# A batch's modulation row, and the first batch's queries, issued by ScalarE in place of SyncE

### What is the reference?

```python
mod = (silu(c) @ wmod).reshape(16, 6, 1, 128)
sa, ca, ga, sb, cb, gb = ...                       # ga, gb kept away from zero
h = layernorm(x) * (1 + ca) + sa
x = x + ga * attention(h)                          # latent projections, 16 heads of 8 + 4 (rotary), causal
h = layernorm(x) * (1 + cb) + sb
x = x + gb * moe(h)                                # rmsnorm, router over 8 experts, top 2, gated FFN 128-352-128
```

### What was edited?

`load_bc` moves from SP's list into ACT's: behind `squares` and ahead of the third exponential of a step, for all 16 batches. It waits for the same `h2_ready` count, for `wog_ready` of two batches before, and for batch 0 for the row's landing in DRAM. `queries_out` of batch 0 (three writes) goes to ACT, right behind its `cont`; the four reads that stack them go to ACT too, behind the values of batch 0. They have semaphores of their own (`q_out0`, `stq_first`), and the waits that count queries take these for batch 0. All other keys and queries stay on SP, in the same order.

```diff
             def emit(i, pre, front, vproj, attn, back, norm, route):
                 g, f, v, a, r, u, q = batches(i)
                 if vproj:
-                    stack(kdram, stk, stk_in, "k_out", v)
-                    stack(qdram, stq, stq_in, "q_out", v)
+                    stack(sp, kdram, stk, stk_in[par(v)], (s["k_out"], 3 * DMA * (v + 1)), v)
+                    if v > 0:
+                        stack(sp, qdram, stq, stq_in[par(v)], queries_written(v), v)
                 if front:
-                    keys_out(f)
-                if attn and a < B - 1:
-                    load_bc(a)
-                if front:
-                    queries_out(f)
+                    keys_out(sp, f)
+                    if f > 0:
+                        queries_out(sp, f)
...
             for b in range(3):
                 load(b)
-            load_bc(B - 1)
...
         @block.scalar
...
+            def load_bc(a):
+
+                if a == 0:
+                    apart(act)
+                    act.wait_ge(s["modrow_out"], DMA)
+                need(act, s["h2_ready"], a - 1)
+                need(act, s["wog_ready"], a - 1)
+                src = modrow[col(a), 0:3 * D].to_broadcast([P, 3 * D])
+                act.dma_start(bc[:, par(a), :], src).then_inc(bc_in[par(a)], DMA)
...
+                if f == 0:
+                    act.wait_ge(s["cont_ready"], 1)
+                    act.wait_ge(s["rope_ready"], 1)
+                    queries_out(act, f)
                 if route:
                     odds(q)
                 if norm:
                     squares(u)
+                if attn:
+                    load_bc(a)
                 if attn:
                     exps(a, 2)
...
+                if v == 0:
+                    stack(act, qdram, stq, s["stq_first"], queries_written(v), v)
                 if norm:
                     normed_in(u, FA)
```

More of the change, by code:

```diff
@@ L203, in adaln_kernel @@
             oh_ready tot_ready dif_ready ex_ready rank_done pos_ready bank_free pd_ready w_ready
-            den_ready q_out k_out dest_ready c0_ready id_ready scat0 scat1""".split()
+            den_ready q_out q_out0 stq_first k_out dest_ready c0_ready id_ready scat0 scat1""".split()
         s = {n: sem(n) for n in names}
@@ L312, in expert_registers, with queries_written, queries_arrived, section @@
             return load, expert
+        def queries_written(f):
+            return (s["q_out0"], 3 * DMA) if f == 0 else (s["q_out"], 3 * DMA * f)
+        def queries_arrived(a):
+            if a == 0:
+                return s["stq_first"], DMA * RG
+            return stq_in[par(a)], (half(a) + par(a)) * (DMA * RG)
+        def section(dram, f, first, rows):
+            return dram[par(f)][first:first + rows].rearrange("r i j n -> (r i j) n")
+        def keys_out(eng, f):
+            need(eng, s["cont_ready"], f + 1)
+            need(eng, stk_in[par(f)], half(f) * (DMA * RG))
+            eng.dma_start(section(kdram, f, 0, DH), cont[:, par(f), 1, :]).then_inc(s["k_out"], DMA)
+            need(eng, s["rope_ready"], f + 1)
+            for c in range(2):
+                rows = kdram[par(f)][DH + 2 * DR * c:DH + 2 * DR * (c + 1)].rearrange("r i j n -> r (i j) n")
+                src = rope[H * DR + DR * c:H * DR + DR * c + 2 * DR, par(f), c:c + 1, :]
+                eng.dma_start(rows, src.to_broadcast([2 * DR, H, S])).then_inc(s["k_out"], DMA)
+        def queries_out(eng, f):
+            if f >= 2:
+                need(eng, *queries_arrived(f - 2))
+            eng.dma_start(section(qdram, f, 0, DH), cont[:, par(f), 0, :]).then_inc(s["q_out" if f else "q_out0"], DMA)
+            for n in range(2):
+                rows = section(qdram, f, DH + 2 * DR * n, 2 * DR).rearrange("(c p) n -> p c n", c=2)
+                eng.dma_start(rows, rope[0:H * DR, par(f), :, :]).then_inc(s["q_out" if f else "q_out0"], DMA)
+        def stack(eng, dram, dst, arrived, written, f):
+            eng.wait_ge(*written)
+            need(eng, s["sc_done"], NQ * f - NQ)
+            for i in range(RG):
+                eng.dma_start(dst[GROUP * i:GROUP * i + ROWS, par(f), :, :], dram[par(f)][:, i])\
+                   .then_inc(arrived, DMA)
         block = ctx.enter_context(nc.Block())
@@ L331, in _ @@
             sp.dma_start(queue[DUMMY * P:(DUMMY + 1) * P, :], cst[:, C_PAD:C_PAD + PAYW]).then_inc(s["dummy_out"], DMA)
[L332 to L368, removed]
             def emit(i, pre, front, vproj, attn, back, norm, route):
@@ L473, in scores @@
                 if j == 0:
-                    need(pe, stq_in[par(a)], (half(a) + 1) * (DMA * RG))
+                    need(pe, *queries_arrived(a))
                     need(pe, stk_in[par(a)], (half(a) + 1) * (DMA * RG))
@@ L807, in emit @@
                     need(act, s["cont_done"], f + 1)
-                    need(act, s["q_out"], 3 * DMA * (f - 1))
+                    if f >= 2:
+                        need(act, *queries_written(f - 2))
                     need(act, s["k_out"], 3 * DMA * (f - 1))
@@ L1177, in emit @@
                     need(dve, s["rope_done"], f + 1)
-                    need(dve, s["q_out"], 3 * DMA * (f - 1))
+                    if f >= 2:
+                        need(dve, *queries_written(f - 2))
                     need(dve, s["k_out"], 3 * DMA * (f - 1))
```

### What does the profiler show before the change?

The page is one execution under the profiler, slowest core; times in us unless marked ns, Lnnn a source line. Parts: engine busy times, 40 slices in busy tenths (PEclk is TensorE's granted clock), DMA queues, the critical chain, the costliest instruction groups (busy, mean ns, idle before and its releaser), DMA issues.

```text
span 440.0 us, 12051 instructions
## 1 busy us (share of the span) xinstructions
PE 356.0 (81%) x3935; PEld 294.8 (67%) x3935; DVE 304.6 (69%) x1013; ACT 267.6 (61%) x464; POOL 237.5 (54%) x309
## 2 busy tenths in 40 slices
PE   3718889999998987989873998979999999998000
PEld 1415567766666764766552898979999999998000
DVE  2414899999889786899792886665555555554293
ACT  2225789998888885888673666635666656663000
POOL 3010243887677665687664377776444444444263
PEclk9976999999999997999896899989999999999555
DMA  8365665666666665666695212233462122210593
GB/s 265 89 142 143 159 156 141 155 159 149 174 167 169 163 148 125 167 160 172 159 337 177 71 57 61 80 90 99 84 125 78 57 60 67 58 39 31 157 303 114
DMA packets 56029, 58.36 MB, mean 133 GB/s; under 512 B 7167, under 2 KB 50176, under 8 KB 55712
## 3 DMA queue, kind: packets, MB, share of 16 engines
q1 hardware_dynamic: 51648, 49.09, 44.0%
q0 software_dynamic: 4320, 8.50, 5.5%
HBM read 33.76 MB, written 24.26 MB: 132 GB/s over the span
## 4 chain that ended last, share of the span: by engine, by line
PE 37%; SPq 34%; DMA 17%; DVE 4%; issue 4%; POOL 2%; ACT 0%; POOLq 0%; ACTq 0%; DVEq 0%
PE SC L650 21%; PE OB L662 10%; SPq L357 9%; DMA qdram<-rope 9%; SPq L337 7%; SPq L367 7%; SPq L352 5%; DMA dn<-down 4%; SPq L360 3%; DVE pt L1315 2%; PE FA L566 2%; DMA kdram<-rope 2%; DMA wm<-wmod 1%; SPq L347 1%; DMA pt<-ydram 1%
## 5 line engine op out<-in xcount | busy, mean ns | idle before, releaser
L718 ACT ACTIVATE pt<-SC 128x1536 f32<-128x1536 f32 x64 | 92.8, 1451 | 34.5 <-PE SC L480 34.5
L650 PE MATMUL SC<-xTs,wgu 128*128 128x128 f32 x852 | 108.6, 278 | 0.0
L1438 POOL DMA_INDIRECT ydram<-ysb,xb x71 | 69.4, 978 | 66.3 <-DVE ysb L1225 57.6
L650 PEld LDWEIGHTS SC<-xTs,wgu 128*128 128x128 f32 x852 | 102.2, 195 | 0.2 <-issue 0.2
L1403 POOL DMA_INDIRECT queue<-pl,dest x64 | 77.1, 1204 | 24.6 <-POOL pl L1393 12.4
L946 DVE SCALAR_TENSOR_TENSOR pt<-pt,cst 128x1024 f32<-128x1024 f32 x64 | 77.8, 1216 | 13.9 <-ACT pt L718 13.7
L480 PE MATMUL SC<-stq,stk 24*128 24x256 f32 (+1 forms) x1024 | 63.0, 362 | 25.8 <-DMA stq<-qdram 21.0
L480 PEld LDWEIGHTS SC<-stq,stk 24*128 24x128 f32 x1024 | 48.6, 194 | 41.0 <-DMA stq<-qdram 23.7
L787 ACT ACTIVATE sg<-SC 128x384 f32<-128x384 f32 x71 | 34.8, 491 | 58.9 <-PE SC L650 58.6
L779 ACT ACTIVATE wgu<-gu,ws 128x704 f32 x71 | 62.6, 882 | 7.0 <-issue 6.9
L662 PE MATMUL OB<-dn,hidT 128*128 x426 | 60.3, 279 | 3.1 <-DVE ysb L1225 3.1
(11 more groups left out here) (155 smaller groups left out, 517.6 us busy)
## 6 DMA issues: line engine op xcount, KB each, us to landing
stk<-kdram SPq DMA_DIRECT2D x64, 96.0 KB
stq<-qdram SPq DMA_DIRECT2D x64, 96.0 KB
xb<-queue SPq DMA_DIRECT2D x71, 65.5 KB, 2.0
kdram<-rope SPq DMA_DIRECT2D x32, 128.0 KB
qdram<-rope SPq DMA_DIRECT2D x32, 128.0 KB, 3.0
pt<-ydram SPq DMA_DIRECT2D x16, 256.0 KB, 5.1
bc<-modrow SPq DMA_DIRECT2D x16, 192.0 KB
gu<-gup SPq DMA_DIRECT2D x1, 2816.0 KB, 12.8
```

The lines of the kernel that those rows point to most:

```text
L650: last = mm(GUB[b % 2][:, n, c * P:(c + 1) * P], wgu[:, b % 2, n, c * P:(c + 1) * P], xTs[:, b % DEEP, :], start=True, stop=True)
L718: af(pt[:, j, :, 0:S + P], SC[:, :, 0:S + P], ACT.Exp, scale=SCALE).then_inc(s["exp_done"], 1)
L1438: G.indirect_dma_start(ydram, bass.IndirectOffsetOnAxis(xb[:, slot(b), D + 1:D + 2].bitcast(u32), 0), ysb[:, slot(b), :], None, bounds_che ...
```

### How fast was the old version?

| what | value |
|---|---|
| median of 3 runs | 440.87 us (439.86 to 446.14) |
| the profiled execution | 441.77 us, of it the span 440.0 us |
| granted TensorE clock, mean | 0.922 of full speed |
| PE busy | 356.0 us (81%) |
| DVE busy | 304.6 us (69%) |
| ACT busy | 267.6 us (61%) |
| POOL busy | 237.5 us (54%) |
| DMA of the hardware queue | 49.09 MB, 44.0% of 16 engines' span |

### What happened to the run time?

The edit saved 1.6% of the run time.

The changed kernel takes 437.62 us in the median of 20 runs (432.49 to 442.58). The kernel before, run 20 times as well, has a median of 444.26 us (439.86 to 447.12); the forecast stood on the first three of these, median 440.87. The ratio after to before is 0.9838, with a 95% interval of 0.9807 to 0.9868: 1.6% faster. Forecast were 435.0 us, 0.9867 of the median that was known. The profiled execution took 434.04 us, its span 432.2.

The account below looks back on a forecast made before the run. SP's issuing was taken to bound the first stage. Rows of batches 0 to 13 (4.9), batch 14's row (0.4) and the first batch (0.6) sum to 5.9 us off the 440.87 median: 435.0 us, range 429 to 438.

Parts of the forecast that it names:

- The bound: First stage: SP's issuing sets the pace, 13.07 us a later batch against 11.40 on ACT, so 1.67 us late.
- The row leaves SP: SP's queue, batches 0 to 13: only one bare issue of 0.35 us a batch goes, 4.9 us in all.
- A pair of steps: Trace start, SP: queries take 5.46 us without a row, row and queries 5.80 with one; only 0.34 us goes.
- queries' issues held for about 5.4 us together: Sign on SP if the forecast is right: without the row, the queries' three issues inherit the hold.
- the 4.9: 14 rows at 0.35 us each off SP; per batch 0.11 at the low end, 2.08 at the high end.
- The first batch: Batch 0's queries leave SP, which reaches the next keys 1.63 us earlier: worth -0.4 to +1.6 us, taken as 0.6.
- What ScalarE takes on: Row issue before the third exponential lies on ACT's chain in full: 11.75 us a batch, 1.32 to spare, costing nothing.
- The end: End of first stage: ACT stood 6.71 us for the experts' weights, so SP's gain comes off there, up to 6.71.
- SP did not stop being the bound: Faster rival, first stage: 1.32 us or more a batch goes, ACT's 11.75 sets the pace; 426.7 us, chance 0.17.
- The forecast's sign that they would be shorter: Sign on TensorE if the forecast is right: waits of the first scores for `stq` shorter but there.
- The row was not just hidden: Hidden rival: queries land no sooner, SP waits at L367 for what it saved at L337; 439.4 us, chance 0.17.
- The slower rival: ACT's row issue is held as SP's was, delaying each third exponential: 450.8 us, at worst 465.6; chance 0.12.

Follow-up runs that it names:

- run 20: Not a label but part of "run 20 times": the kernel before, unchanged, executed 20 times, median 444.26 us (439.86 to 447.12).
- keys on 16 partitions: Changed kernel with the keys' rotary part written by one transfer of 16 rows, not two of 8: 422.87 us, 0.9547; same made from the kernel before: 423.60 us.
- the kernel that left them out: Kernel before with the rows of batches 2 to 15 left out, later batches using the two that are there: 439.27 us, ratio 0.9929.
- the first batch alone: Changed kernel with the row back on SP; only the first batch's queries out and back are on ScalarE: 441.67 us, ratio 0.9996.
- the kernel with seven: Changed kernel with six more transfers of 512 bytes behind each row on ScalarE: 585.31 us.
- the row alone: Kernel before with only `load_bc` moved to ScalarE, first batch left on SP: 440.64 us, ratio 0.9937; measured again 436.58 us, 0.9857.

### Why was the prediction right?

**The bound.** Right in the number: SP sets the pace of the first stage, and when it was relieved for good (keys on 16 partitions), the pace became 11.4 to 11.7 us a batch, as the 11.40 read between two exponentials said. That this is ScalarE's chain was not in the reading: TensorE was busy for all of those 11.40 us, and the 11.75 us given for ScalarE with the row did not come; the period is 11.4 to 11.7 us with the row on ScalarE and without.

**The row leaves SP: 0.35 us and not 2.08.** Right, and this is the step on which the forecast rested. Fourteen rows had been issued in 31.5 us. Their leaving made the queries' issues 90.3 - 63.2 = 27.1 us longer. What SP saved is 31.5 - 27.1 = 4.4 us; the sum had 4.9. A pair of steps at the start of the trace, one with a row and one without, had told as much as fourteen rows with a median of 2.08. That bytes cost nothing, which the sum assumed, agrees with the kernel that left them out, to some 2 us. The sign "queries' issues held for about 5.4 us together" was too low: they take 90.3 / 15 = 6.0.

**How much of the 4.9 reaches the period.** The size was right in the end, by terms that I did not have, so its nearness is in part luck. SP's loop in the two profiled executions, added up from its own list, in us:

| | before | changed |
|---|---|---|
| keys' issues | 27.6 | 28.0 |
| queries' and rows' issues | 95.1 | 90.3 |
| reads of the stacks | 54.5 | 51.8 |
| gaps ahead of the reads of `stk`, the keys' landing | 2.6 | 6.0 |
| gaps ahead of the reads of `stq`, the queries' landing | 5.4 | 6.0 |
| other gaps | 4.8 | 3.8 |
| loop | 190.0 | 185.9 |

(95.1 is 63.2 + 31.9, with the row of batch 14.) I had expected some of the saving to go to the queries' landing, and named no other. Most of what goes, goes to the keys': 3.4 us, of 4.8 saved. The reads, 2.7 us shorter, make up for it, and the loop ends 4.1 us shorter. In the three other executions of these two kernels it is the same: issues 4.9 to 6.4 us shorter, all gaps together 3.3 to 4.4 longer, reads 3.6 to 5.2 shorter. The two go together: in the four executions, the four reads of `stk` take 1.55 us in the median where SP waited 0.4 us or more ahead of them, and 1.89 where it waited less. Reads and the two landing gaps add up to 62.4 us before and 60.9 to 64.2 in the four, so a wait seems to stand for time in which the reads would have been held, and the shorter issues reach the loop. No experiment sets this apart from chance: with the first batch alone, where the row is still on SP, the reads are 2.5 us shorter too. The sum's 0.35 a batch was near the measured 4.1 / 15 = 0.27, in part for a reason that isn't settled.

**The first batch.** 10.28 us to the second keys in place of 11.32, 1.04 us, within my -0.4 to +1.6: SP leaves out 1.63 us of reads, the four reads of the keys took 2.20 in place of 1.54 us here, and the keys landed at 25.79, no later against their issue than before (8.04 us and 8.11 from the keys' first write). The queries beside them did not slow them. The second execution of the changed kernel has 9.47 us for this step, 1.85 less than before and past my range. In the time neither can be seen.

**What ScalarE takes on.** The price was right, 0.33 us, and its place was wrong. I wrote that the issue lies on ScalarE's chain in full. Changed kernel, ScalarE in order of time:

```profile
161.56 0.31 ACT L764 ACTIVATE sqj<-h 128x128 f32<-128x128 f32 x1
161.62 0.34 ACTq L723 DMA_DIRECT2D bc<-modrow  x1
161.77 0.19 ACT L764 ACTIVATION_READ_ACCUMULATOR sqj<-h 128x1 f32 x1
162.06 1.45 ACT L732 ACTIVATE pt<-SC 128x1536 f32<-128x1536 f32 x1
```

The issue starts at 161.62, while the second square is running (161.56 to 161.87), and the exponential starts 0.10 us after the accumulator is read, where it started 0.05 us before that read had ended. So it costs about 0.15 us (0.17 by the medians of 14 steps of each kernel), because ScalarE's queue issues the transfer beside the arithmetic ahead of it. Only an issue that is held, as in the kernel with seven, stops what stands behind it.

**The end.** The weights' second issue came 5.71 us earlier, the sum had 5.9. Of the 5.71, 0.52 us is an earlier start of the first keys, which the change has no part in. The span is 7.8 us shorter; the remaining 2.1 lie in the second stage. There the time from the weights' landing to the end is 203.0 us before and 201.0 after, and 202.4 and 204.6 in the two executions of the row alone: chance. So from the profiled pair the change's own part is 1.0 + 4.1 = 5.1 us, and from the runs 1.3 to 1.9%, which is 5.9 to 8.6 us of 444.26: the forecast gain lies at its lower end. The forecast of 435.0 us stood on a median of three runs that was 3.4 us below that of 20.

**The rivals.** SP did not stop being the bound: TensorE's waits for `stq` are in the trace. The forecast's sign that they would be shorter did not come (13.7 us in place of 12.1, the first batch left aside). The row was not just hidden, since the median of 20 lies 6.6 us below that of before; but the mechanism of this rival, waits at L354 for what was saved at L337, took 4.0 us (3.4 + 0.6 in the table) of 4.8. The slower rival's mechanism is real, as the kernel with seven issues shows, and did not come into play.

### What carries over to other kernels?

When an issue on a queue takes six times its bare time, find out which transfer ahead of it is slow, before moving the issue: here 2.08 us looked like the price of a row, and moving it gave back 0.3, since the next transfer in the queue inherited the hold. A pair of steps with and without the suspect in the same trace tells it for nothing. And the mended transfer (16 rows in one, in place of twice 8) was worth three times the change, and left nothing of the change that these runs can show.

### What was not expected of the hardware?

- The same 256 KB, from the same kind of source, landed 4.47 us after their issue as one transfer of 16 rows (18.26 to the reads at 22.73 for the first batch, keys on 16 partitions) and 6.80 us after the last issue as two of 8. The Trainium skill, page "DMA: Bandwidth & Descriptors", section "Rules for kernel authors", says that an outermost dimension of size below 16 confines a transfer to at most that many engines, and recommends a multiple of 16 outermost. The runs agree in the time; which engines were used no view here shows.
- A transfer issued by ScalarE starts while the arithmetic ahead of it is still running (161.62 against 161.87), and costs its chain about 0.15 us of its 0.33.
- Transfers of 512 bytes can hold their issuer as long as those of 128 KB: six behind a row of 192 KB took 7.74 us beside SP's keys and queries, but 2.84 and 3.67 us in the two steps where SP wrote none.
- With the keys on 16 partitions, the chain that ended last has nearly no SP left and goes through POOL's indirect writes (L1426). Whether the next gain lies there, or with TensorE and VectorE, which were busy nearly throughout, no run here shows:

```profile
PE 37%; POOL 27%; issue 14%; DVE 10%; DMA 6%; ACT 2%; SPq 1%; ACTq 1%; POOLq 1%; DVEq 0%
PE SC L652 19%; POOL queue L1426 12%; PE OB L664 9%; POOL pl L1416 3%; POOL rstd L1403 2%; POOL ydram L1461 2%; DVE pt L968 2%; DVE pt L1338 2%; POOL root L1406 2%; PE SC L482 2%; PE FA L568 2%; POOL wog L1384 1%; DMA wm<-wmod 1%; DMA pt<-ydram 1%; DMA stq<-qdram 1%
```
